# Attention on eight cores: the bank of sums is emptied at once, the output is formed later from four buffers

### Which function is being tuned?

```python
def reference(x, W_kqv, cn_w1..cn_b4, gc_w1..gc_b3, adaptive_range):     # x: 8 x 4096 x 1024
    xn = _layernorm(x, axis=-1)
    # attention, 16 heads of 64, ALiBi slopes 2^(-(h+1)/2)
    kqv = xn @ W_kqv.T
    k, q, v = split into heads
    score = einsum('bhsd,bhnd->bhsn', q, k) / 32 + slope[h] * (n - s)
    s = einsum('bhsn,bhnd->bhsd', softmax(score), v)
    # gate: three cycles of a four-layer net on out, and silu of what they leave
    gf = _global_net(xn.mean(axis=1, keepdims=True))
    out = xn
    for _ in range(3):
        combined = 0.7 * gf + 0.3 * _coupling_net(out)
        out = out + (0.1 + adaptive_range * (combined - 0.5) * 2.0) * _twist(out)
    g = _silu(out)
    return x + s * g
```

### What does the change do?

VectorE's list for attention gets a third kind of entry. `O` is now the copy of bank 6 alone, into one of four buffers (two before); `N` is the rest of the output. The plan puts `O` and the emptying of a projection (`W`) where they were, and an `N` in front of one of them where its own count of time leaves 8 units, which is one round of two groups, or where the buffer is needed. Within `N`, the pass that divides and the pass that multiplies with the gate, over 256 columns each, become four operations over 64 columns that do both.

```diff
-NPB, NST = 4, 4
+NPB, NST, NACC = 4, 4, 4
@@ Plan.build
-            for op in self.pe[len(self.pe) - len(scores) - len(products) - len(work):]:
+            for k, op in enumerate(self.pe[len(self.pe) - len(scores) - len(products) - len(work):]):
                 if op[0] == "AV" and self.last[self.groups[op[1]][:2]] == op[1]:
-                    self.dve.append(("O", self.jno[self.groups[op[1]][:2]]))
+                    urgent.append((8 * r + k, ("O", self.jno[self.groups[op[1]][:2]])))
                 if op[0] == "W" and op[2] == 3:
-                    self.dve.append(("W", op[1]))
+                    urgent.append((8 * r + k, ("W", op[1])))
+        free, made, taken = 0, 0, 0
+        for when, op in urgent:
+            while made < taken and (when - free >= 8 or op == ("O", made + NACC)):
+                self.dve.append(("N", made))
+                made += 1
+                free += 8
+            self.dve.append(op)
+            free = max(free, when) + 3
+            taken += op[0] == "O"
+        self.dve += [("N", n) for n in range(made, taken)]
@@ build_program
-    ACC = [at(f"ACC{i}", [128, 4 * VW], F32, 169.5 + 1.25 * i) for i in range(2)]
+    ACC = [at(f"ACC{i}", [128, 4 * VW], F32, (169.5, 170.75, 175, 182.25)[i]) for i in range(NACC)]
@@ dve_program
+            elif op[0] == "O":
+                n = op[1]
+                VE.wait_ge(tAV, P.last[P.jobs[n]] + 1)
+                VE.tensor_copy(out=ACC[n % NACC][:], in_=BANK[6][:, 0:4 * VW]).then_inc(vO, 1)
             else:
 
                 n = op[1]
                 k = n % NST
                 dn, rd = den[:, 0:4], den[:, 4:8]
-                acc = ACC[n % 2].rearrange("p (h j d) -> p h j d", h=2, d=VW)
-                out = SST[k].rearrange("p (j h d) -> p h j d", j=2, h=2)
-                VE.wait_ge(tAV, P.last[P.jobs[n]] + 1)
-                VE.tensor_copy(out=ACC[n % 2][:], in_=BANK[6][:, 0:4 * VW]).then_inc(vO, 1)
+                acc = ACC[n % NACC].rearrange("p (b d) -> p b d", d=VW)
                 VE.drain()
-                VE.tensor_reduce(out=dn, in_=ACC[n % 2].rearrange("p (b d) -> p b d", d=VW)[:, :, 64:66],
-                                 axis=AX.X, op=AOP.add)
+                VE.tensor_reduce(out=dn, in_=acc[:, :, 64:66], axis=AX.X, op=AOP.add)
                 VE.drain()
                 VE.reciprocal(out=rd, in_=dn)
-                VE.drain()
                 if n >= NST:
                     VE.wait_ge(sSO[k], 16 * (n // NST))
-                VE.tensor_tensor(out=out, in0=acc[:, :, :, 0:64],
-                                 in1=rd.rearrange("p (h j) -> p h j", h=2).unsqueeze(3).to_broadcast([128, 2, 2, 64]),
-                                 op=AOP.mult)
+                VE.wait_ge(sGX[k], 32 * (n // NST + 1))
                 VE.drain()
-                VE.wait_ge(sGX[k], 32 * (n // NST + 1))
-                VE.tensor_tensor(out=SST[k][:], in0=SST[k][:], in1=GS[k][:], op=AOP.mult)
+                for h in range(2):
+                    for j in range(2):
+                        b, c0 = 2 * h + j, 128 * j + 64 * h
+                        VE.scalar_tensor_tensor(out=SST[k][:, c0:c0 + 64], in0=acc[:, b, 0:64], scalar=rd[:, b:b + 1],
+                                                in1=GS[k][:, c0:c0 + 64], op0=AOP.mult, op1=AOP.mult)
                 VE.drain()
                 VE.tensor_tensor(out=SST[k][:], in0=SST[k][:], in1=XS[k][:], op=AOP.add).then_inc(vF, 1)
```

More of the change, by code:

```diff
@@ L97, in build @@
         pieces = [(u, q) for u in self.units[self.n_early:] for q in range(4)]
-        done, credit = 0, 0.0
+        done, credit, urgent = 0, 0.0, []
         for r in range((n + 1) // 2 + 2):
```

### What did one profiled run look like?

One profiled execution on the slowest core, in us unless ns is written; L12 is line 12 of the kernel. 1 busy time (PEld: TensorE's weight loads), 2 busy tenths in 40 slices (PEclk: granted clock), 3 DMA queues, 4 the chain that ended last, 5 costly groups with the idle time before them and its releaser, 6 DMA issues.

```text
span 1628.9 us, 49517 instructions; the slowest of 8 cores (1615.5 to 1628.9 us)
## 1 busy us (share of the span) xinstructions
PE 1410.3 (87%) x18394; PEld 958.8 (59%) x18394; DVE 782.5 (48%) x1607; ACT 1339.4 (82%) x2009; POOL 50.1 (3%) x104
## 2 busy tenths in 40 slices
PE   1787899999999958999999989998989898777875
PEld 1675788888888744456544565544555554443443
DVE  3683778787878942222222221233222234555545
ACT  1355789898988839999999999999999998766665
POOL 2330000000000000000000000000000000000000
PEclk9997999999999988999999999999999999889777
DMA  9742021212121153111211111211112212343333
GB/s 190 201 144 60 1 105 53 105 53 105 54 91 66 53 143 86 31 31 32 48 28 31 32 28 38 51 37 48 47 41 60 61 46 71 88 110 93 94 89 92
DMA packets 122390, 115.58 MB, mean 71 GB/s; under 512 B 8368, under 2 KB 106928, under 8 KB 121776
## 3 DMA queue, kind: packets, MB, share of 16 engines
q1 hardware_dynamic: 118848, 101.26, 20.2%
q0 software_dynamic: 3312, 11.14, 4.2%
HBM read 89.96 MB, written 33.55 MB: 76 GB/s over the span
## 4 chain that ended last, share of the span: by engine, by line
PE 72%; DVE 10%; issue 6%; DMA 4%; DVEq 4%; ACT 3%; POOL 0%; SPq 0%; ACTq 0%; POOLq 0%
PE PS L730 18%; PE PS L748 16%; PE PS L496 13%; PE PS L512 10%; PE PS L596 8%; PE PS L591 3%; DMA XT<-x 3%; PE PS L524 2%; DVE ACC L1363 2%; ACT PB L860 2%; DVEq L1364 2%; DVE SST L1377 2%; DVE SST L1372 2%; DMA XF<-x 1%; DVE den L1368 1%
## 5 line engine op out<-in xcount | busy, mean ns | idle before, releaser
L860 ACT ACTIVATE PB<-PS 128x1024 bf16<-128x1024 f32 (+2 forms) x1088 | 913.3, 1047 | 95.1 <-PE PS L730 90.8
L730 PE MATMUL PS<-QT,KT 64*128 64x256 bf16 x3888 | 378.9, 280 | 34.4 <-ACT PB L860 18.9
L748 PEld LDWEIGHTS PS<-VB,PB 128*128 128x128 bf16 x7776 | 285.0, 99 | 204.4 <-issue 204.1
L748 PE MATMUL PS<-VB,PB 128*128 128x66 bf16 x7776 | 356.3, 197 | 50.1 <-DVE ACC L1363 49.5
L730 PEld LDWEIGHTS PS<-QT,KT 64*128 64x128 bf16 x3888 | 152.7, 95 | 259.8 <-issue 230.8
L496 PE MATMUL PS<-XB,W 128*128 128x256 bf16 x1536 | 208.6, 277 | 0.0
L596 PE MATMUL PS<-XB,WQ 128*128 128x512 bf16 x512 | 164.0, 405 | 41.4 <-DVE QT L1212 34.2
L512 PE MATMUL PS<-H,W 128*128 128x256 bf16 x1536 | 182.9, 276 | 10.5 <-ACT H L785 9.7
L1363 DVE COPY ACC<-PS 128x264 f32<-128x264 f32 x128 | 54.9, 429 | 253.2 <-PE PS L748 252.5
L512 PEld LDWEIGHTS PS<-H,W 128*128 128x128 bf16 x1536 | 150.5, 99 | 33.5 <-issue 14.6
L496 PEld LDWEIGHTS PS<-XB,W 128*128 128x128 bf16 x1536 | 150.5, 99 | 18.6
(11 more groups left out here) (99 smaller groups left out, 1262.8 us busy)
## 6 DMA issues: line engine op xcount, KB each, us to landing
XT<-x SPq DMA_DIRECT2D x32, 512.0 KB, 5.6
XF<-x SPq DMA_DIRECT2D x32, 512.0 KB, 5.3
g_s<-TY SPq DMA_DIRECT2D x32, 512.0 KB, 3.1
GS<-g_s SPq DMA_DIRECT2D x128, 128.0 KB, 2.5
XS<-x SPq DMA_DIRECT2D x128, 128.0 KB, 2.5
out<-SST SPq DMA_DIRECT2D x128, 128.0 KB, 1.8
WKV<-wkv POOLq DMA_DIRECT2D x8, 512.0 KB, 6.4
W<-w POOLq DMA_DIRECT2D x1, 2048.0 KB, 19.2
```

The lines of the kernel that those rows point to most:

```text
L730: x = TE.matmul(BANK[2 * (g % 3) + b % 2][:, (b // 2) * 256:(b // 2 + 1) * 256], KT[i][hh * 64:(hh + 1) * 64, (nt - KT0[i]) * 128:(nt - KT ...
L748: x = TE.matmul(BANK[6][:, (2 * hh + j) * VW:(2 * hh + j + 1) * VW], PB[g % NPB][:, col_of(b) + j * 128:col_of(b) + (j + 1) * 128], vbv[i] ...
L860: x = SE.activation(out=dst[:, k, t], in_=src[:, k, t], func=AF.Exp, bias=-MARGIN, scale=1.0 / 32.0)
```

### How fast was the old version?

| | |
|---|---|
| time, median of 3 runs (range) | 1631.53 us (1630.4 to 1632.25) |
| the profiled execution's own time | 1630.43 us |
| its span, slowest core (all cores) | 1628.9 us (1615.5 to 1628.9) |
| busy: TensorE, ScalarE, VectorE | 1410.3, 1339.4, 782.5 us |
| the chain that ended last | PE 72%, DVE 10%, issue 6%, DMA 4%, DVEq 4%, ACT 3% |
| 1000 to 1100 us: busy TensorE, ScalarE, VectorE; clock | 93.96, 100.00, 26.48 us; 1.00 |
| 1400 to 1500 us: the same | 77.61, 71.35, 54.77 us; 0.89 |
| 1500 to 1600 us: the same | 77.54, 65.96, 53.78 us; 0.80 |
| one reciprocal (128x4) from 1330 us on, mean | 178 ns |
| one copy of a bank of queries (L1212) from 1330 us on, mean, count | 686 ns, 28 |

### Faster or slower?

Run time went down by 2.7%.

The changed kernel took 1583.97 us (median of 4 runs, 1583.29 to 1593.43) where the kernel before took 1630.97 us beside it; the ratio is 0.9728, 95% interval 0.9689 to 0.9767. That is 44 us less by the ratio, 47 us by the medians. The profiled execution took 1584.19 us.

The account below looks back on a forecast made before the run. ScalarE's exponential was taken to bound attention until 1330 us, then TensorE's waits for VectorE: 64 us, less 17 us for copies and some 7 us for outputs still ahead, about 40 us gained. Forecast 1591 us, range 1570 to 1613.

Parts of the forecast that it names:

- The main cause: Attention from 1330 us: each copy waits for the whole output chain of the job before; copies 2.48 us apart.
- The fused operations: VectorE's output: four operations over 64 columns, 0.23 us each, 0.9 us together against 0.85 us for the two passes removed.
- Projections: From 1330 us: TensorE's 27.2 us before projections, waiting for VectorE to empty bank 7, counted in the 64 us to gain.
- Copies: From 1330 us: TensorE's 36.7 us wait for copies goes, less a floor of 17 us and some 7 us.
- some 7 us: From 1330 us: what is lost where the plan still puts an output ahead of a copy.
- lets four copies go first: VectorE's list, last stage: four copies go ahead, and the rest goes into the eight groups of the next long job.
- The earlier stages: 780 to 1330 us: ScalarE's exponential sets the pace; TensorE lost only 10.3 us to copies, 0.25 us each.
- one drain less pays for it: VectorE's output: a drain saved covers four operations at 0.9 us against 0.85 us, so no VectorE work is saved.
- The clock: TensorE: fewer gaps should raise the granted clock from 0.80, ScalarE's work taking part back; no size given.
- The forecast way to the other side: Attention: four small operations at 0.42 us each force deferred outputs ahead of copies and projections; 1645 us; slower: 0.05.

Follow-up runs that it names:

- outputs into the long job: The change with its plan counting 6 units for an output instead of 8; 1559.39 us, ratio 0.9568 to the kernel before.

### Why was the prediction right in time and in cause, and wrong in its terms?

The prediction was 1591 us in a range of 1570 to 1613; 1584 us was measured. The cause was right. That the time came so near is in part luck, since the errors of the terms largely cancelled. The sum took some 19 us too much off for the copies and left out 6 us that the end of the kernel gives back; and it counted nothing for the earlier stages (21 us) and for TensorE's clock (15 us).

**The main cause, right.** VectorE works its list in order, and in attention three kinds of work share it: the copy of the bank of sums (bank 6), for which TensorE's next products wait; the emptying of a projection's bank (bank 7), for which its next projection waits; and the rest of an output, for which none of the computing engines waits. Before, the rest of an output (about 2 us) stood right behind its copy and so ahead of the other two. The change lets both pass it. With the new order alone, and the old two passes, the kernel took 1595.53 us, ratio 0.9770: 37 us, where the whole change gave 44 us. (The fused operations alone gave 19 us; the two parts overlap.) The Trainium skill, "Perfetto Trace Analysis", section "Tensor Engine Instruction (MATMUL, LD_WEIGHTS)", says that VectorE's queue is a strict FIFO while TensorE's may pull weight loads ahead. The trace agrees as far as it shows: before the change a copy in an unbroken row came 2.48 us after the one ahead of it, behind the whole output, and never overtook one.

**Both must pass.** With the fused operations in place and the order of before, the kernel took 1610.94 us. Letting only projections pass the outputs as well gave 1604.62 us; TensorE's wait moved from the projection (22.6 to 1.7 us in the last stage) to the copy (29.1 to 52.4 us). Letting only copies pass, with all outputs that are owed put ahead of a projection's bank, gave 1665.82 us, 34 us slower than before the change, with 74.3 us of waits for that bank. Only with both free did it take 1583.97 us.

**Projections, right.** The 27.2 us that TensorE waited from 1330 us on before projections were forecast to go, and went (0.4 us are left in the last stage).

**Copies, wrong.** The prediction left 24 us of the 36.7 us wait for copies: 17 us for copies at their own price and "some 7 us" for outputs still put ahead of them. 43.0 us were measured, so some 26 us, not 7, lie above the copies' own price. The step that failed is the reading of the plan: the change "lets four copies go first". The plan puts an output only where 8 units are left before the next copy or projection, and a shorter gap is lost. So the backlog of four is hardly worked off, the fourth buffer is full, and 48 of the 64 copies of the last stage have an older output directly ahead of them. In VectorE's list (O a copy, N the rest of an output) that reads `O105 N102 O106 N103 O107`, with copies 2.29 us apart. With 6 units charged for an output instead of 8, 26 of the 64 copies are left in that place; the wait fell to 25.9 us and the time to 1559.39 us. And letting an output be at most two copies late instead of four took the same time, 1583.63 us.

**The earlier stages, missed.** The prediction looked there at the wait for copies alone (10.3 us, 0.25 us each) and counted no gain. The projections stood behind outputs there too: 8.0, 5.2 and 11.4 us of TensorE's time in the three stages, the waits of projections (L591, L596) for the emptying of their bank (L1208, L1212). In the third stage before (core 4):

```profile
PE PS L596 <- DVE QT L1212: 5.9, 7, 1.4
...
PE PS L591 <- DVE KT L1212: 2.7, 2, 1.4
PE PS L591 <- DVE VB L1208: 2.6, 2, 1.3
...
PE PS L596 <- DVE KT L1212: 0.2, 1, 0.2
```

And after:

```profile
PE PS L608 <- DVE QT L1224: 0.7, 3, 0.2
...
PE PS L608 <- DVE KT L1224: 0.2, 1, 0.2
```

ScalarE sets the pace in those stages and had 6.0, 3.7 and 9.4 us of idle time; after, it had 0.0, 0.0 and 0.5, and the stages were 6.5, 4.2 and 10.2 us shorter, 20.9 us together. The first two got that from letting projections pass the outputs, without the copies (190.2 and 234.7 us by the median core, as with both). The third got it only when copies could pass as well (301.8 us without, 292.6 with).

**The fused operations, right in price and wrong in effect.** Four operations over 64 columns were estimated at 0.9 us and took 0.87 us. That "one drain less pays for it", so that nothing is saved, was too low: the four overlap (0.28 us each, 0.87 us together), where two passes of 0.42 us have a gap of 0.14 us between them, and the gap ahead of them shrank from 0.14 to 0.07 us, so that copies in a row came every 2.29 us instead of 2.48. In the old order that alone was worth 19 us (ratio 0.9886), in the last stage. The Trainium skill, "VectorE: DVE Perf Modes", section "Rules for kernel authors", advises not to fuse chained operations for speed but to keep their number small. Here two operations became four and the chain got shorter by 0.13 us (2.42 to 2.29 us between copies), with four that need no result of each other in place of a pair that did; the measurement decides.

**The clock, right in direction and under-counted.** TensorE was granted 0.84 of full speed in the last stage before and 0.90 after. Of the 30.3 us, 15.0 are idle time and 15.4 are less busy time for the same matmuls. The prediction named the clock but gave it no term, since ScalarE's work would take part of it back. No such loss shows: ScalarE does not bind the last stage (177.9 us busy of 229.3), and its waits for scores from 1330 us on fell from 74.8 to 42.8 us.

**The end, missed.** Outputs still owed at the last copy stretch the end from 4.7 to 10.4 us.

Put together, for core 4 before and core 0 after: 20.9 us in three early stages (0 forecast), 30.3 us in the last (about 40 forecast, from 1330 us on), 0.7 us ahead of attention, less 5.6 us given back at the end (0 forecast): 46.3 us, by which their spans differ (1628.9 and 1582.6 us). **The forecast way to the other side**, four small operations at 0.42 us each and 1645 us in all, did not come: the four took 0.87 us together.

### What carries over to other kernels?

When an engine works a list in order, sort its entries by who waits for them: work that no engine waits for goes behind all the work that some engine does, not behind one kind of it, or the wait only changes its name. A plan that defers work must also have room to work it off; look for a backlog that stays full, because then each urgent entry has one deferred entry ahead of it and deeper buffers do nothing. In a stage where TensorE is neither quite busy nor at full clock, idle time taken away can bring more than itself: here the stage changed by 1.3 to 2.9 times the idle time (table below).

### What did the runs show of the hardware that was not expected?

Over the kernels, less idle time of TensorE in the last stage went with a higher granted clock, with one exception. These are cores with all 2334 matmuls recorded:

| kernel | last stage, us | TensorE busy | idle | clock |
|---|---|---|---|---|
| only copies pass | 287.7 | 203.0 | 84.7 | 0.81 |
| before | 259.6 | 196.9 | 62.7 | 0.84 |
| only projections pass | 244.8 | 188.1 | 56.7 | 0.87 |
| fused only | 240.0 | 185.5 | 54.5 | 0.88 |
| new order only | 235.8 | 182.8 | 53.0 | 0.89 |
| two copies late at most | 227.7 | 176.2 | 51.5 | 0.93 |
| the change | 229.3 | 181.6 | 47.7 | 0.90 |
| outputs into the long job | 204.7 | 175.4 | 29.4 | 0.93 |

From before to the last row, 33.3 us of idle time went and 21.6 us of busy time with it, for the same matmuls. A figure such as 0.84 is a mean over stretches at 2.4 GHz and at 1.2 GHz; before the change one pair of query matmuls took 0.59 us at 1379 us and another 1.04 us at 1524 us. The sum of idle time doesn't settle it alone: with 51.5 us the clock was 0.93, with 47.7 us 0.90. Nor does it order the cores of one kernel: in the kernel of the last row, core 1 had 31.2 us of idle time and a clock of 0.97, core 2 had 27.7 us and 0.91. What else decides was not tried, and that idle time is the cause is not shown by this table.
